# Node phases of the last two layers: gamma, beta, products and sums of gated rows moved to GpSimd, second mix buffer, new order of batches

## The diff under test

GpSimd gets three functions. `scale_rows` (layer 2) adds beta to the states into one of two buffers and multiplies the centred rows by gamma into one of two others; VectorE then only adds the two. `products` (layer 3) multiplies the `mix` rows by the attention vectors, `add_both` adds the gated halves. There are two `mix` buffers; ScalarE fills the next batch's between the first and the second gate of a batch, and VectorE gates in place. VectorE takes the states and statistics of batch b - 1 between the reductions and the score of batch b. GpSimd's selections are made one batch ahead in layer 2 and two in layer 3.

```diff
         heads = out7[0:TP].rearrange("p b f -> p (b f)")[:, 0:CH * ROWW].rearrange("p (c f) -> p c f", f=ROWW)
         own = work[:, 0:NB * D].rearrange("p (j f) -> p j f", f=D)
-        mix = work[:, NB * D:NB * D + BT * 2 * D].rearrange("p (b f) -> p b f", f=2 * D)
+        mixes = [work[:, NB * D:NB * D + BT * 2 * D].rearrange("p (b f) -> p b f", f=2 * D),
+                 g[:, 2 * BT:4 * BT, :].rearrange("p (b k) f -> p b (k f)", k=2)]
         mix_a = work[:, NB * D + BT * 2 * D:NB * D + 2 * BT * 2 * D].rearrange("p (b f) -> p b f", f=2 * D)
         mix_sq = out7
+        scaled_rows = out7[:].rearrange("p b f -> p (b f)").rearrange("p (k b f) -> p k b f", k=2, f=D)
+        shifted_states = [ht7, h7]
         bst = sb("bst", [P, BT, 6])
         mv = sb("mv", [P, 2, BT, 2])
         var, std, rstd, nshift = (sb(n, [P, 2, BT]) for n in ("var", "std", "rstd", "nshift"))
...
+            def scale_rows(b):
+                if b >= 1:
+                    pool.wait_ge(applied, b)
+                if b >= 2:
+                    pool.wait_ge(added, b - 1)
+                pool.tensor_tensor(shifted_states[b % 2][:], states(b), beta_b[:].unsqueeze(1).broadcast_to([P, BT, D]), ALU.add)
+                pool.wait_ge(centred, b + 1)
+                pool.tensor_tensor(scaled_rows[:, b % 2], nt7[:], gamma_b[:].unsqueeze(1).broadcast_to([P, BT, D]), ALU.mult)
+                pool.drain()
+                pool.sem_inc(rows_scaled, 1)
+            def products(b):
+                pool.wait_ge(mix_copied, b + 2)
+                if b >= 1:
+                    pool.wait_ge(products_read, b)
+                pool.tensor_tensor(mix_a, mixes[b % 2], a_b[:, 0:2 * D].unsqueeze(1).broadcast_to([P, BT, 2 * D]),
+                                   ALU.mult).then_inc(products_ready, 1)
+            def add_both(b):
+                pool.wait_ge(gated, b + 1)
+                pool.tensor_tensor(nt7[:], mixes[b % 2][:, :, 0:D], mixes[b % 2][:, :, D:], ALU.add).then_inc(both_ready, 1)
             for l, table in enumerate((x, xl_d, a_d, x3_d)):
                 if l in (1, 2):
                     pool.wait_ge(rows_stored, 16 + 16 * NBAT * l)
...
                         rank_rows_out(1, b_d, b)
                     for b in range(NBAT - 2, NBAT):
                         rank_rows_out(1, b_d, b)
-                if l >= 2:
+                if l == 2:
+                    select(2, 0)
                     for b in range(NBAT):
-                        select(l, b)
+                        if b + 1 < NBAT:
+                            select(2, b + 1)
+                        scale_rows(b)
+                if l == 3:
+                    select(3, 0)
+                    products(0)
+                    select(3, 1)
+                    for b in range(NBAT):
+                        if b + 2 < NBAT:
+                            select(3, b + 2)
+                        if b + 1 < NBAT:
+                            products(b + 1)
+                        add_both(b)
         OWN_BANKS = (0, 1)
         OWN_ROWS = (range(0, 4), range(4, BT))
...
             def inner_norm(b):
-                apply_norm(y7, nt7, 0, NBAT + (0 if b == 0 else 2 * b - 1), centred)
+                apply_norm(y7, nt7, 0, NBAT + (0 if b == 0 else 2 * b - 1), centred, (rows_scaled, b) if b >= 1 else None)
             def new_states(b):
-                apply_norm(h7, x7, 1, NBAT + (2 * NBAT - 1 if b == NBAT - 1 else 2 * b + 2), applied,
+                apply_norm(scaled_rows[:, b % 2], x7, 1, NBAT + (2 * NBAT - 1 if b == NBAT - 1 else 2 * b + 2), applied,
                            (state_stored, 16 + 16 * b))
                 act.wait_ge(applied, b + 2)
                 act.dma_start(x3_d[b * BT * P:(b + 1) * BT * P, :].rearrange("(j k) f -> k j f", k=P),
...
             def mix_rows(b):
                 act.wait_ge(sums_done, 2 * NBAT + b + 2)
-                act.wait_ge(mix_read, NBAT + b + 1)
+                if b >= 2:
+                    act.wait_ge(both_ready, b - 1)
                 for k in range(4):
                     c = 2 if k < 3 else 1
-                    last = nc.scalar.activation(mix[:, 2 * k:2 * k + c, :],
+                    last = nc.scalar.activation(mixes[b % 2][:, 2 * k:2 * k + c, :],
                                                 bank[4 + k][:, 0:c * 2 * D].rearrange("p (r f) -> p r f", f=2 * D), ACT.Relu)
                 last.then_inc(mix_copied, 1)
             def squares(b):
-                act.drain()
-                nc.scalar.activation(mix_sq[:], mix, ACT.Square).then_inc(square_ready, 1)
-
-            def gates(b):
-                for k in range(3):
-                    gate(z_mix, k, 3 * NBAT + 3 * b + k)
+                act.wait_ge(mix_copied, b + 2)
+                nc.scalar.activation(mix_sq[:], mixes[b % 2], ACT.Square).then_inc(square_ready, 1)
             def results(b):
                 apply_norm(y7, x7, 0, 3 * NBAT + b, out_ready, (out_stored, 16 + 16 * b))
...
                 act.dma_start(out[b * BT * P:(b + 1) * BT * P, :].rearrange("(j k) f -> k j f", k=P),
                               x7[:]).then_inc(out_stored, 16)
-            def mix_step(b):
-
-                mix_rows(b)
-                if not is_batch(b, NBAT - 1):
-                    copy_rows_2(b + 1)
-                first = is_batch(b, 0)
-                if not first:
+            copy_rows_2(0)
+            mix_rows(0)
+            copy_rows_2(1)
+            for b in range(NBAT):
+                squares(b)
+                gate(z_mix, 0, 3 * NBAT + 3 * b)
+                if b >= 1:
                     root(4 * NBAT + b - 1)
-                squares(b)
-                gates(b)
-                if not first:
+                if b + 1 < NBAT:
+                    mix_rows(b + 1)
+                gate(z_mix, 1, 3 * NBAT + 3 * b + 1)
+                gate(z_mix, 2, 3 * NBAT + 3 * b + 2)
+                if b + 2 < NBAT:
+                    copy_rows_2(b + 2)
+                if b >= 1:
                     results(b - 1)
-
-            copy_rows_2(0)
-            for b in range(NBAT):
-                mix_step(b)
             root(4 * NBAT + NBAT - 1)
             results(NBAT - 1)
...
                 dve.drain()
                 norm_stats(y7)
-            def scaled(b):
-
-                dve.wait_ge(centred, b + 1)
-                dve.wait_ge(applied, b + 1)
-                v.tensor_tensor(h7[:], nt7[:], bc7(gamma_b[:]), ALU.mult)
-                dve.drain()
-
             def residual(b):
-                v.tensor_tensor(h7[:], h7[:], bc7(beta_b[:]), ALU.add)
-                dve.drain()
-                v.tensor_tensor(h7[:], h7[:], states(b), ALU.add)
-                dve.drain()
-                norm_stats(h7, 1)
+                to = scaled_rows[:, b % 2]
+                dve.wait_ge(rows_scaled, b + 1)
+                v.tensor_tensor(to, to, shifted_states[b % 2][:], ALU.add).then_inc(added, 1)
+                dve.drain()
+                norm_stats(to, 1)
             updated(0)
             norm_shift(2 * NBAT)
             for b in range(1, NBAT):
                 updated(b)
-                scaled(b - 1)
                 norm_shift(2 * NBAT + 2 * b - 1)
                 residual(b - 1)
                 norm_shift(2 * NBAT + 2 * b, 1)
-            scaled(NBAT - 1)
             residual(NBAT - 1)
             norm_shift(2 * NBAT + 2 * NBAT - 1, 1)
...
             parts = "p b (k f) -> p (b k) f"
-            def dots(b):
-                dve.wait_ge(mix_copied, b + 2)
-                v.tensor_tensor(mix_a, mix, a_b[:, 0:2 * D].unsqueeze(1).broadcast_to([P, BT, 2 * D]), ALU.mult)
-                dve.drain()
-                v.tensor_reduce(z_mix[:, 0, :], mix_a.rearrange(parts, k=2), AX_X, ALU.add)
-
-            def gates(b):
-                count = 3 * NBAT + 3 * b
+            def mix_sums(b):
+                dve.wait_ge(products_ready, b + 1)
+                v.tensor_reduce(z_mix[:, 0, :], mix_a.rearrange(parts, k=2), AX_X, ALU.add).then_inc(products_read, 1)
                 dve.wait_ge(square_ready, b + 1)
                 v.tensor_reduce(z_mix[:, 1, :], mix_sq[:].rearrange(parts, k=2), AX_X, ALU.add)
                 dve.drain()
                 squared_norm(z_mix)
-                score(z_mix, 2, count)
-                elu(z_mix, count)
-                sigmoid(z_mix, count)
-                v.tensor_tensor(mix_a.rearrange(parts, k=2), mix.rearrange(parts, k=2),
+            def gate_rows(b):
+                v.tensor_tensor(mixes[b % 2].rearrange(parts, k=2), mixes[b % 2].rearrange(parts, k=2),
                                 z_mix[:, 3, :].unsqueeze(2).broadcast_to([P, BT * 2, D]), ALU.mult)
                 dve.drain()
-                dve.sem_inc(mix_read, 1)
-                v.tensor_tensor(nt7[:], mix_a[:, :, 0:D], mix_a[:, :, D:], ALU.add)
-                dve.drain()
+                dve.sem_inc(gated, 1)
+            def new_rows(b):
+                dve.wait_ge(both_ready, b + 1)
```

(36 more changed lines are left out.)

## The computation

```python
x = _layernorm(x + L0(x)); x = _layernorm(x + L1(x))        # not touched by the change
# layer 2: agg = segment_sum of edge messages
updated = x + relu(agg @ Wn + bn)
x = _layernorm(x + (_layernorm(updated) * gamma + beta))
# layer 3: nsum = segment_sum(x[src], dst), h_neigh = nsum / deg
fs, fn = x @ w_self + b_self, h_neigh @ w_neigh + b_neigh
low, high, identity = relu(fs + fn), relu(fs - fn), relu(x @ w_id + b_id)
def att(v, a, b): return sigmoid(elu5(v / (norm(v) + 1e-16) @ a + b))
x = _layernorm(x + 3.0 * (att(low) * low + att(high) * high + att(identity) * identity))
```

## Where the time went without the edit

| what | value |
|---|---|
| time, median of 3 runs | 4713.42 us (4706.82 to 4715.36) |
| profiled execution, its own time | 4712.34 us |
| span of its trace | 4710.5 us |
| busy, whole span | PE 3292.4, PEld 2714.1, DVE 2576.1, ACT 841.1, POOL 3284.2 us |
| chain that ended last, by engine | POOL 39%, issue 17%, PE 10%, DMA 4%, DVE 4%, ACT 2% |
| layer 2 node phase, addition of beta (L1702), 7 times | first and last start 3450.1 and 3523.3 us |
| layer 2 node phase, window 3450 to 3523 us | DVE busy 59.90, ACT 44.06, POOL 8.84, PE 28.09 us |
| layer 3 node phase, addition of the states (L1819), 7 times | first and last start 4579.6 and 4699.2 us |
| layer 3 node phase, window 4579 to 4699 us | DVE busy 102.91, ACT 66.97, POOL 26.72, PE 62.68 us |

### One profiled run, no edit

How to read it: one execution, slowest core, us unless ns; L and a number is a source line. 1 busy time by engine, 2 the same in 40 slices (tenths; PEclk the granted TensorE clock), 3 DMA queues, 4 the chain that set the end, 5 groups by cost and what they waited for, 6 DMA issues and landing times.

```text
span 4710.5 us, 79631 instructions
## 1 busy us (share of the span) xinstructions
PE 3292.4 (70%) x19067; PEld 2714.1 (58%) x19068; DVE 2576.1 (55%) x6455; ACT 841.1 (18%) x2555; POOL 3284.2 (70%) x3346
## 2 busy tenths in 40 slices
PE   5566666655888888887358898999935655666654
PEld 3444444444877777776258888888834443444443
DVE  7555555644777777775445555555563323333338
ACT  0000000003333333332111111111140000100015
POOL 6777777745777777775677777777717777777741
PEclk9999999857898888887679999999975555555567
DMA  4151212223777777774256666666522111111221
GB/s 99 51 167 52 53 53 53 53 61 95 189 190 185 193 187 191 183 191 117 59 141 154 154 154 154 154 153 154 126 69 54 52 52 52 52 52 52 52 58 58
DMA packets 603733, 514.04 MB, mean 109 GB/s; under 512 B 100254, under 2 KB 535245, under 8 KB 603614
## 3 DMA queue, kind: packets, MB, share of 16 engines
q0 software_dynamic: 105728, 217.12, 18.6%
q10 hardware_dynamic: 204320, 151.41, 12.0%
q1 hardware_dynamic: 293566, 144.21, 11.7%
HBM read 411.46 MB, written 91.26 MB: 107 GB/s over the span
## 4 chain that ended last, share of the span: by engine, by line
POOL 39%; issue 17%; PE 10%; DMA 4%; DVE 4%; ACT 2%; DVEq 1%; POOLq 0%; ACTq 0%; SPq 0%
POOL g L496 37%; PE bank L590 8%; DMA g<-xl,srcq 2%; PE bank L595 2%; POOL b_by_rank L538 1%; DMA g<-a_src,srcq 1%; POOL acc L529 1%; DVE bst L1345 1%; DMA g<-x,srcq 0%; ACT acc L930 0%; ACT h L999 0%; ACT out L980 0%; DVE work L1811 0%; DVE z_mix L1805 0%; DVE z_mix L1800 0%
## 5 line engine op out<-in xcount | busy, mean ns | idle before, releaser
L590 PE MATMUL bank<-quads,g 128*128 128x128 f32 x3136 | 802.0, 436 | 773.8 <-DMA g<-x,srcq 421.4
L590 PEld LDWEIGHTS bank<-quads,g 128*128 128x128 f32 x3136 | 689.4, 324 | 968.5 <-issue 968.5
L1295 DVE TENSOR_TENSOR acc<-bank,acc 128x512 f32 x588 | 406.8, 692 | 1093.8 <-PE bank L590 1051.9
L496 POOL DMA_INDIRECT g<-x,srcq x784 | 751.5, 959 | 292.4 <-issue 235.5
L496 POOL DMA_INDIRECT g<-xl,srcq x784 | 781.4, 997 | 239.3 <-issue 228.6
L496 POOL DMA_INDIRECT g<-in_x,srcq x784 | 755.0, 963 | 259.1 <-issue 237.3
L496 POOL DMA_INDIRECT g<-a_src,srcq x784 | 765.1, 976 | 238.9 <-issue 230.7
L595 PE MATMUL bank<-ident,g 128*128 128x128 f32 x1617 | 480.2, 302 | 306.2 <-DMA g<-xl,srcq 164.9
L590 PE MATMUL bank<-quads,work 128*128 128x128 f32 x3136 | 636.0, 295 | 0.0
L590 PEld LDWEIGHTS bank<-quads,work 128*128 128x128 f32 x3136 | 534.4, 213 | 0.0
L942 ACT COPY srcq<-srct 128x4 int32 (+1 forms) x784 | 149.6, 191 | 1981.4 <-PE bank L590 1842.4
(11 more groups left out here) (334 smaller groups left out, 4865.7 us busy)
## 6 DMA issues: line engine op xcount, KB each, us to landing
partial<-acc ACTq DMA_DIRECT2D x196, 288.0 KB
work<-local_rank ACTq DMA_DIRECT2D x392, 128.0 KB
work<-xr_by_rank SPq DMA_DIRECT2D x784, 64.0 KB
work<-b_by_rank SPq DMA_DIRECT2D x784, 64.0 KB
work<-in_rel_t ACTq DMA_DIRECT2D x196, 128.0 KB
g<-in_x,srcq POOLq DMA_INDIRECT x784
g<-xl,srcq POOLq DMA_INDIRECT x784
g<-a_src,srcq POOLq DMA_INDIRECT x784
```

The source lines that it names most:

```text
L496: pool.indirect_dma_start(g[:, s * TQ + t, :], None, table, bass.IndirectOffsetOnAxis(srcq[:, s * TQ + t:s * TQ + t + 1].bitcast(U32), 0), ...
L590: return nc.tensor.matmul(to, lhsT, rhs, start=start, stop=stop, skip_group_check=True)
L1295: v.tensor_tensor(window, partial_bank(l, q)[:, :], window, ALU.add).then_inc(partial_copied, 1)
```

## Measured

Run time stayed within half a per cent, up by 0.29%.

| what | before | after |
|---|---|---|
| time, median | 4713.33 us (4701.94 to 4715.91, 14 runs) | 4724.89 us (4717.79 to 4736.19, 13 runs) |
| ratio, 95% interval | | 1.0029 (1.0020 to 1.0038) |
| profiled execution, its own time | 4712.34 us | 4717.87 us |
| span of its trace | 4710.5 us | 4716.1 us |
| layer 2 node phase, first norm to the first gather of layer 3 | 3440.5 to 3536.3: 95.8 us | 3436.8 to 3533.4: 96.6 us |

What follows compares the result with a forecast made beforehand. The prediction took VectorE to set the pace in the last node phase. It took 6 us net there and 4 us in layer 2 off 4713.4 us, giving 4703 us, range 4688 to 4719 us.

Steps and rivals of the forecast that it cites:

- the term of 3.2 us: Layer 3's node phase: the first product and last sum hide behind nothing on GpSimd, costing (4.2 - 2.0) + (2.1 - 1.1) us.
- the gain of the steps: Layer 3's node phase: each batch falls from 20.1 to 18.5 us, 9.6 us over six batch steps.
- half of the product's length and more as the hold: Layer 3's gates: GpSimd's 4.2 us product holds VectorE's small instructions that long; 1.6 of 3.1 us a batch remain.
- The sum of the halves: Layer 3: GpSimd's 2.1 us sum falls beside VectorE's reductions, which were taken to run on undisturbed.
- The statistics between the gates: Layer 3: moving them and ScalarE's refill between the gates hides turns between the engines; no separate size given.
- a gain of 4 us: Layer 2's node phase: VectorE loses two passes of 1.09 us a batch, giving 0.7 us a batch, 4 us in all.
- beta hidden beside the statistics: Layer 2's node phase: GpSimd's beta pass can hide beside VectorE's statistics; no separate size given.
- The way to the other side: Product holds gate chain and refill: layer 3's batch 22 us, layer 2 gains nothing, 4728 us; slower by over 0.2%: 0.15.
- The pace of 20.07 us: Layer 3's node phase: VectorE's time from one multiplication by the gates to the next, taken as nearly all busy.

## Afterwards

### Why the prediction was wrong

The prediction was 4703 us, faster by 10; the kernel took 4724.89 us, slower by 11.6 us. The main cause of the slowdown is GpSimd's product of 128x1792 by the attention vectors in layer 3, and above all its place in the first batch. With that product alone given back to VectorE the kernel took 4715.30 us, 9.6 us less; with only one seventh of it done it took 4707.44 us, 17.5 us less. Layer 3's node phase, from the first filling of the buffer `mix` to the end, grew by 14.5 us.

The prediction's sum for this phase was 9.6 us gained over the six steps from the first multiplication by the gates to the seventh, less 3.2 us because the first product and the last sum hide behind nothing. Measured, the six steps gained 3.5 us (116.2 against 119.6 us), and 18.0 us were lost outside them, 17.1 ahead of the first multiplication and 0.9 behind the last. So the term of 3.2 us failed most, by 14.8 us, and the gain of the steps by 6.1 us.

- The start. The prediction counted only that the first product is longer on GpSimd than on VectorE. But the product waits for the first filling of the buffer; the second selection stands behind it in GpSimd's queue, TensorE's second sums and the second filling wait for the selection, and by the new order the first batch's exp stands behind that filling on ScalarE. The exp came 23.7 us after the first filling and not 11.9. Another 5.3 us were lost behind it, since the third selection's product and the second batch's product each held a small VectorE instruction (2.00 and 3.63 us and not 0.17). Swapping selection and product alone brought TensorE's second sums from 10.7 to 6.5 us after the first filling and the kernel to 4717.74 us (7.2 us less; 4.9 us by the trace). The prediction worked the later batches out as a cycle and left the order of the queues at the start out.
- The hold on VectorE. The prediction had the two engines exclude each other and took half of the product's length and more as the hold, so that 1.6 of 3.1 us a batch would remain. The direction of the mechanism was right and its size wrong: the hold was 3.3 to 3.6 us of 3.96, since the first small instruction that reads two tensors waits to the product's end, and all that follows waits with it. The middle batches went from 19.52 to 20.63 us and not to 18.5 (another execution of the old code took 18.94). With the product back they took 19.24 us, with a seventh of it 17.41 us. Over the five steps from the second multiplication on, the changed kernel still gained 1.3 us (97.8 against 99.1 us), because the last of them, with no next product and no next filling beside it, took 15.1 us; the forecast was five times 1.6 us. With the product back these five took 98.1 us: over them the product on GpSimd cost no more than it saved, and the 9.6 us lie at the start.
- The sum of the halves was taken to cost VectorE nothing, since it falls beside a reduction. In the changed kernel that is so, the reduction took 2.02 us beside it. With the product back on VectorE at that place the same sum lengthened it from 2.02 to 3.95 us.
- The statistics between the gates were to hide turns between the engines. In the second batch they did the opposite: with the product back on VectorE the second reduction came as early as before the change (26.6 us after the first filling in both), and the multiplication 5.3 us later (39.3 against 34.0; another execution of the old code had 36.2), since the addition of the first batch's states and their statistics, 3.5 us, now stood between the two; before the change they were done while ScalarE filled the buffer. This is read from the traces and was not tried by itself.
- In layer 2 a gain of 4 us was expected. The phase took 96.6 us after 95.8 us: 2.2 us a batch left VectorE, and 3.2 us of hold came. Beta and gamma both fell on the small instruction that ends the statistics (1.43 and 1.57 us and not 0.17), and a selection's comparison held another one (0.71 us and not 0.17). With this half of the change alone the kernel took 4709.21 us, ratio 0.9994 (0.9985 to 1.0004): no measurable difference. The prediction had beta hidden beside the statistics; it began when the large first pass of the statistics was over, the second pass was not held beside it (0.58 us, as elsewhere), the small instruction behind it was.
- The way to the other side that it named, the product holding the whole chain of the gates in each batch, 4728 us, is 3 us from the measured time by luck: its sum was made of 22 us steps; the steps were 20.6 us, and the rest was lost at the start.

The pace of 20.07 us, "nearly all busy", from which the prediction set out was that of one batch, in which VectorE was busy for 17.41 us; the six steps before the change took 18.4 to 22.2 us.

The Trainium skill, page "SBUF — State Buffer", section "Who interferes with whom", says that a VectorE instruction with two inputs in SBUF contends with a GpSimd instruction that reads SBUF, that the one that issued first keeps the other off for its whole length, and that a reduction does not contend. The trace agrees: a small instruction with two inputs took 3.61 us behind the product, VectorE's own product took 3.95 us behind the sum, the reduction beside the sum took 2.02 us. The same section counts tensor_scalar among the operations that can take the shared pair; the statistics' last instruction is one, and was held.

What stays open: with the product back on VectorE, so that no selection stood behind it, and with the first two refills behind the exps, layer 3's node phase was still 5.3 us longer than before (153.0 against 147.7 us), though the kernel took 4711.12 us, no measurable difference to before. Counted from layer 3's last gather the difference nearly vanishes, 185.9 against 185.1 us, and another execution of the old code of this phase took 179.0 us; so single traces do not settle a rest of this size. In total the runs do not account for the few us by which gathers and sweeps differ from one execution to another.

### What to carry to other kernels

In these runs work moved from VectorE to GpSimd could pay only where VectorE ran instructions meanwhile that were not held: a reduction, a reciprocal, the two large passes of the statistics. Count the length of the GpSimd product or sum as a hold on the next VectorE instruction that reads two tensors or that combines a tensor with a constant (both were held, for up to 3.6 us), however small it is, and compare that with what was taken away. When an instruction that waits for a late signal enters an in-order queue, look at what stands behind it, in the first batch above all: a cycle worked out for the steady state does not show it. Swapping two calls is cheaper to try than moving work.

### What the runs showed of the hardware

GpSimd's comparison of 128x896 bf16 elements is an exception to the full hold. In the changed kernel's layer 2 it ran for 2.52 us from 3479.15 us; an instruction with two inputs of VectorE that came 0.31 us later took 0.71 us and the next one 0.17 us while the comparison still ran for 1.4 us more by the profile. So it kept VectorE off for about its first 1.0 us only, while the products and sums of f32 pairs (2.08 and 3.96 us) kept it off to their end. The hold also went the other way: with the product back on VectorE and the later refills, a comparison that by the profile began 0.04 us before VectorE's product of 2.03 us took 4.38 us, and the product was not lengthened. The page of the Trainium skill named above has each such instruction hold the pair for its whole length; for this form the trace shows less.
